# Expert chunks interleaved with the last attention group, one PSUM bank per chunk stage, four routing blocks

### Which function is being tuned?

```python
g = patches @ W1n.T + b1n                       # noisy linear layers, 256 -> 128
h = (g * tanh(softplus(g)) * (patches @ W2n.T + b2n)) @ W3.T + b3 + position_code
a = layernorm(h)                                # attention: distances of q to q
h = h + softmax(100 * scale * -(|q|^2 + |q'|^2 - 2 q.q')) @ v @ W_proj + b_proj
x = layernorm(h)
sel = sigmoid(x @ expert_sel.T)                 # [T, 32]
val, idx = top_k(sel, 2)
h = h + sum_k val_k * (relu(x @ keys[idx_k]) @ values[idx_k])
```

### What does the change do?

- Four blocks of 8 tiles in place of 12, 12 and 8: 48 chunks in place of 40.
- Transposed rows, hidden rows and results of a chunk have one PSUM bank each (0, 4, 2) in place of two; the order in the loop is f_m1(n), f_tp(n+1), f_m2(n) on TensorE and f_h(n), f_xT(n+1), f_y(n), store on ScalarE.
- Chunks 0 to 4 are written out between the pieces of attention group 7; both halves of its scores are made one after the other. The steps of groups 6 and 7 after attention (projection, layer norm, logits, top two) stand next to each other in each engine's order.
- The keys' ring holds 4 chunks in place of 2; keyc, hexT and yb have memory of their own.
- A table (combine_after) says after which chunk each tile is combined; stores of the output go between the loads of chunks.

The diff, cut to its core:

```diff
-    GB = (3, 3, 2)
+    GB = (2, 2, 2, 2)
...
-    LAG = 5
+    KR = 4
+    COMBINE_AT = 18
+    combine_after = []
+    for b in range(BLOCKS):
+        for t in range(BT[b]):
+            at = max(COMBINE_AT, sum(SCH[:b + 1]) + 2)
+            combine_after.append(max(at, combine_after[-1] + 1) if combine_after else at)
+    assert LAST[-2] == GROUPS - 3
     HP = 32
     VW = HD + 1
     VROW = 3 * 2 * VW + 64
     assert L == 64 and D == 128 and HID == 128 and HALVES == 2
     EPS = 1e-5
-    V_BANK, N_BANK, N_BANK_LAST = 6, 5, 7
+    V_BANK = (6,) * (BLOCKS - 2) + (2, 3)
+    N_BANK = (5,) * (BLOCKS - 2) + (1, 5)
+    ROW_BANK, HID_BANK, Y_BANK = 0, 4, 2
+
+    def x2_at(g):
+        return 0 if g == GROUPS - 1 else 1
+
+    def bank_of(g):
+        return 6 if g == GROUPS - 1 else 7
...
-        keyc = arena_b[:, 0:2 * GTOK].rearrange("p (u t d) -> p u t d", u=2, t=GT)
-        o = 3 * GTOK
-        hexT = arena_b[:, o:o + 2 * GTOK].rearrange("p (u t) -> p u t", u=2)
-        o += 2 * GTOK
-        yb = arena_b[:, o:o + 2 * GTOK].rearrange("p (u t d) -> p u t d", u=2, t=GT)
-        experts_end = o + 2 * GTOK
-
+        keyc = sb("keyc", [P, KR, GT, HID])
+        hexT = sb("hexT", [P, 2, GTOK])
+        yb = sb("yb", [P, 2, GT, D])
...
+                for g in range(GROUPS):
+                    if n == combine_after[GT * g + GT - 1] + 4:
+                        store_out(g)
             for g in range(GROUPS):
-                store_out(g)
+                if combine_after[GT * g + GT - 1] + 4 >= CHUNKS:
+                    store_out(g)
...
-                act.activation(xgT[:, n % 2], banks[n % 2][:, :], ACT.Copy).then_inc(S["rowsT_copied"], 1)
+                act.activation(xgT[:, n % 2], banks[ROW_BANK][:, :], ACT.Copy).then_inc(S["rowsT_copied"], 1)
...
-                act.activation(hexT[:, n % 2], banks[2 + n % 2][:, :], ACT.Relu).then_inc(S["hidden_done"], 1)
+                act.activation(hexT[:, n % 2], banks[HID_BANK][:, :], ACT.Relu).then_inc(S["hidden_done"], 1)
...
-                act.activation(yb[:, n % 2].rearrange("p t d -> p (t d)"), banks[4 + n % 2][:, :], ACT.Copy)\
+                act.activation(yb[:, n % 2].rearrange("p t d -> p (t d)"), banks[Y_BANK][:, :], ACT.Copy)\
...
-            e_oT(GROUPS - 1)
-            e_rstd2(GROUPS - 1)
-            e_x2(GROUPS - 1)
-            e_sel(GROUPS - 1)
+            G = GROUPS - 1
+            e_oT(G - 1)
+            for r in range(4):
+                e_exp(G, r)
             f_xT(0)
-            for n in range(CHUNKS):
+            f_h(0)
+            e_oT(G)
+            e_rstd2(G - 1)
+            f_xT(1)
+            f_y(0)
+            store_chunk(0)
+            e_rstd2(G)
+            f_h(1)
+            f_xT(2)
+            e_x2(G - 1)
+            f_y(1)
+            store_chunk(1)
+            e_x2(G)
+            e_sel(G - 1)
+            f_h(2)
+            f_xT(3)
+            e_sel(G)
+            f_y(2)
+            store_chunk(2)
+            f_h(3)
+            f_xT(4)
+            f_y(3)
+            store_chunk(3)
+            f_h(4)
+            f_xT(5)
+            f_y(4)
+            store_chunk(4)
+            for n in range(5, CHUNKS):
+                f_h(n)
                 if n + 1 < CHUNKS:
                     f_xT(n + 1)
-                f_h(n)
-                if n >= 1:
-                    f_y(n - 1)
-                    store_chunk(n - 1)
-            f_y(CHUNKS - 1)
-            store_chunk(CHUNKS - 1)
+                f_y(n)
+                store_chunk(n)
...
+                if g >= GROUPS - 3:
+                    key_copy(g - GROUPS + 3)
...
-            d_ln2(GROUPS - 1)
-            d_ln2_apply(GROUPS - 1)
-            dve.wait_ge(S["ld_exp"], 32)
-            dve.wait_ge(S["qv_in_psum"], GT * GROUPS)
-            key_copy(0)
-            key_copy(1)
-            d_top(GROUPS - 1)
+            G = GROUPS - 1
+            d_o(G, 0)
+            d_route_units(BLOCKS - 2)
+            d_o(G, 1)
+            d_route_slots(BLOCKS - 2)
+            d_etab(BLOCKS - 2)
+            d_ln2(G - 1)
+            key_copy(2)
+            d_ln2(G)
+            d_ln2_apply(G - 1)
+            d_ln2_apply(G)
+            key_copy(3)
+            d_top(G - 1)
+            d_top(G)
+            key_copy(4)
             d_route_units(BLOCKS - 1)
             d_route_slots(BLOCKS - 1)
             d_etab(BLOCKS - 1)
-            for n in range(CHUNKS):
-                if n + 2 < CHUNKS:
-                    key_copy(n + 2)
-                if n >= SCH[0] + LAG:
-                    combine(n - SCH[0] - LAG)
-            for t in range(CHUNKS - SCH[0] - LAG, TILES):
-                combine(t)
+            for n in range(5, CHUNKS):
+                key_copy(n)
+                if n in combine_after:
+                    combine(combine_after.index(n))
+            for t in range(TILES):
+                if combine_after[t] >= CHUNKS:
+                    combine(t)
...
-            for g in range(GROUPS):
-                nxt, old = g + 1 < GROUPS, g >= 1
+            for g in range(GROUPS - 1):
+                nxt, old = True, g >= 1
...
-                if n >= 2:
-                    pe.wait_ge(S["rowsT_copied"], n - 1)
-                for t in range(GT):
-                    mm = pe.transpose(banks[n % 2][:, P * t:P * t + P], xg[:, n % XR, t], ident[:, :])
+                if n == 0:
+                    pe.wait_ge(S["bT_low_copied"], GROUPS)
+                else:
+                    pe.wait_ge(S["rowsT_copied"], n)
+                for t in range(GT):
+                    mm = pe.transpose(banks[ROW_BANK][:, P * t:P * t + P], xg[:, n % XR, t], ident[:, :])
                 mm.then_inc(S["rowsT_in_psum"], 1)
 
             def f_m1(n):
 
                 pe.wait_ge(S["rowsT_copied"], n + 1)
                 pe.wait_ge(S["keys_copied"], GT * (n + 1))
-                if n < 2:
-
-                    pe.wait_ge(S["probs_ready"], 4 * GROUPS)
-                    pe.wait_ge(S["heads_done"], 2 * GROUPS)
-                if n >= 2:
-                    pe.wait_ge(S["hidden_done"], n - 1)
-                for t in range(GT):
-                    mm = pe.matmul(banks[2 + n % 2][:, P * t:P * t + P], keyc[:, n % 2, t], xgT[:, n % 2, P * t:P * t + P],
+                if n == 0:
+                    pe.wait_ge(S["probs_ready"], 4 * (GROUPS - 1) + 2)
+                else:
+                    pe.wait_ge(S["hidden_done"], n)
+                for t in range(GT):
+                    mm = pe.matmul(banks[HID_BANK][:, P * t:P * t + P], keyc[:, n % KR, t], xgT[:, n % 2, P * t:P * t + P],
                                    start=True, stop=True)
                 mm.then_inc(S["hidden_ps"], 1)
 
-            held = {}
-
-            def m2_experts(n):
+            def f_m2(n):
 
                 b, c = block_chunk(n)
                 if c == 0:
                     pe.wait_ge(S["tile_expert_done"], b + 1)
-                _, held[n] = nc.values_load_multi_w_load_instructions(
+                _, experts = nc.values_load_multi_w_load_instructions(
                     etab[0:1, b, c * GT:c * GT + GT], engines=[mybir.EngineType.PE], min_val=0, max_val=E - 1,
                     skip_runtime_bounds_check_because="1 to E of the E experts begin at or before a unit, and d_etab takes one off")
-
-            def f_m2(n):
-
-                experts = held.pop(n)
                 pe.wait_ge(S["hidden_done"], n + 1)
-                if n >= 2:
-                    pe.wait_ge(S["y_copied"], n - 1)
+                if n == 0:
+                    pe.wait_ge(S["ld_exp"], 32)
+                    pe.wait_ge(S["slots_done"], 2 * (BLOCKS - 1))
+                else:
+                    pe.wait_ge(S["y_copied"], n)
                 for t, e in enumerate(experts):
-                    mm = pe.matmul(banks[4 + n % 2][:, P * t:P * t + P], hexT[:, n % 2, P * t:P * t + P],
+                    mm = pe.matmul(banks[Y_BANK][:, P * t:P * t + P], hexT[:, n % 2, P * t:P * t + P],
                                    values_sb[:, bass.ds(e, 1), :].rearrange("p a d -> p (a d)"),
                                    start=True, stop=True)
                 mm.then_inc(S["y_in_psum"], 1)
-            pe.wait_ge(S["ld_exp"], 32)
-            t_ot(GROUPS - 1)
-            t_y(GROUPS - 1)
-            t_x2(GROUPS - 1)
-            t_l(GROUPS - 1)
-            pe.wait_ge(S["heads_done"], 2 * GROUPS)
+
+            G = GROUPS - 1
+            t_ot(G - 1)
+            t_s(G, 0)
+            t_s(G, 1)
+            f_tp(0)
+            t_o(G, 0)
+            t_count(BLOCKS - 2)
+            t_before(BLOCKS - 2)
+            t_first(BLOCKS - 2)
+            t_o(G, 1)
+            t_row(BLOCKS - 2)
+            t_y(G - 1)
+            f_m1(0)
+            t_ot(G)
+            f_tp(1)
+            f_m2(0)
+            t_y(G)
+            f_m1(1)
+            f_tp(2)
+            t_x2(G - 1)
+            f_m2(1)
+            t_x2(G)
+            t_l(G - 1)
```

(86 more changed lines are left out.)

### What does the profiler show before the change?

The page is one execution under the profiler, slowest core; times in us unless marked ns, Lnnn a source line. Parts: engine busy times, 40 slices in busy tenths (PEclk is TensorE's granted clock), DMA queues, the critical chain, the costliest instruction groups (busy, mean ns, idle before and its releaser), DMA issues.

```text
span 331.5 us, 8936 instructions
## 1 busy us (share of the span) xinstructions
PE 255.2 (77%) x3167; PEld 217.2 (66%) x3167; DVE 176.9 (53%) x765; ACT 177.9 (54%) x379; POOL 150.3 (45%) x165
## 2 busy tenths in 40 slices
PE   1799965798999989999777379799998997960000
PEld 0345544677988879898666369799998997950000
DVE  3258898353877878778644553132245542642320
ACT  2279996674776828658121127577665766640000
POOL 5603545200000027773177777700277737777770
PEclk9999997599999999999675659999999999996555
DMA  5999998000000001113411127877899999773221
GB/s 160 386 400 406 404 361 294 1 4 2 4 2 4 4 9 51 60 50 112 114 55 52 53 91 227 263 226 223 239 261 249 237 280 291 203 197 100 74 79 40
DMA packets 60905, 51.97 MB, mean 157 GB/s; under 512 B 4672, under 2 KB 51392, under 8 KB 60608
## 3 DMA queue, kind: packets, MB, share of 16 engines
q1 hardware_dynamic: 35648, 32.53, 29.6%
q10 hardware_dynamic: 21120, 10.49, 10.6%
q0 software_dynamic: 4096, 8.40, 9.1%
HBM read 24.14 MB, written 27.26 MB: 155 GB/s over the span
## 4 chain that ended last, share of the span: by engine, by line
PE 47%; DMA 18%; DVE 10%; POOL 9%; ACT 8%; issue 6%; ACTq 1%; POOLq 0%; DVEq 0%
DMA y_rows<-arena_b 17%; PE bank L973 8%; POOL arena_a L321 7%; PE bank L1101 6%; PE bank L1063 5%; PE bank L1077 5%; PE bank L1012 4%; ACT arena_b L566 3%; PE bank L1116 3%; PE bank L1039 2%; PE bank L1250 2%; PE bank L1029 2%; PE bank L1109 1%; PE bank L1272 1%; PE bank L984 1%
## 5 line engine op out<-in xcount | busy, mean ns | idle before, releaser
L315 POOL DMA_INDIRECT xg_rows<-xn,pos_u x64 | 61.8, 965 | 91.0 <-DVE pos_u L881 72.4
L321 POOL DMA_INDIRECT arena_a<-y_rows,pos_u x64 | 60.9, 951 | 46.5 <-DMA y_rows<-arena_b 23.0
L931 DVE COPY arena_b<-keys_sb 128x128 f32 x160 | 26.7, 235 | 50.8 <-PE bank L1250 49.0
L1250 PE MATMUL bank<-arena_a,arena_b 128*128 128x128 f32 x320 | 44.5, 283 | 7.1 <-ACT arena_a L552 4.6
L1250 PEld LDWEIGHTS bank<-arena_a,arena_b 128*128 128x128 f32 x320 | 39.6, 195 | 10.0 <-ACT arena_a L552 7.1
L1272 PE MATMUL bank<-values_sb,arena_b 128*128 x320 | 42.2, 275 | 0.0
L1272 PEld LDWEIGHTS bank<-values_sb,arena_b 128*128 128x128 f32 x320 | 38.9, 192 | 0.1
L552 ACT ACTIVATE arena_a<-bank 128x512 f32<-128x512 f32 x40 | 23.9, 598 | 25.2 <-PE bank L1250 9.8
L973 PE MATMUL bank<-arena_a,wn_t 128*128 128x512 f32 x64 | 30.5, 626 | 2.3 <-DVE wn_t L624 2.3
L566 ACT ACTIVATE arena_b<-bank 128x512 f32<-128x512 f32 x40 | 24.0, 599 | 13.3 <-DMA y_rows<-arena_b 12.2
L939 DVE SCALAR_TENSOR_TENSOR h<-arena_a,topw,h 128x128 f32<-128x128 f32 x32 | 11.2, 349 | 30.3 <-DMA arena_a<-y_rows,pos_u 30.3
(11 more groups left out here) (139 smaller groups left out, 446.2 us busy)
## 6 DMA issues: line engine op xcount, KB each, us to landing
xg_rows<-zeros SPq DMA_DIRECT2D x40, 256.0 KB, 3.3
arena_a<-xg_rows SPq DMA_DIRECT2D x40, 256.0 KB, 4.3
y_rows<-arena_b ACTq DMA_DIRECT2D x40, 256.0 KB, 4.0
arena_a<-patches_t SPq DMA_DIRECT2D x8, 512.0 KB, 8.4
keys_sb<-keys_t SPq DMA_DIRECT2D x1, 2048.0 KB, 12.8
values_sb<-values_t SPq DMA_DIRECT2D x1, 2048.0 KB, 17.1
tokens_out<-arena_a SPq DMA_DIRECT2D x8, 256.0 KB, 3.8
xg_rows<-xn,pos_u POOLq DMA_INDIRECT x64, 2.2
```

The lines of the kernel that those rows point to most:

```text
L315: pool.indirect_dma_start(xg_dram[b], bass.IndirectOffsetOnAxis(ap=pos_u[:, k, t:t + 1], axis=0), xn[:, t, :], None).then_inc(S[f"scat{b}" ...
L321: pool.indirect_dma_start(yg[:, t % YR, k, :], None, y_dram[block_of(t)], bass.IndirectOffsetOnAxis(ap=pos_u[:, k, t:t + 1], axis=0))\
L931: dve.tensor_copy(keyc[:, n % 2, t:t + 1, :], keys_sb[:, bass.ds(e, 1), :]).then_inc(S["keys_copied"], 1)
L1250: mm = pe.matmul(banks[2 + n % 2][:, P * t:P * t + P], keyc[:, n % 2, t], xgT[:, n % 2, P * t:P * t + P], start=True, stop=True)
```

### How fast was the old version?

| | |
|---|---|
| time, median of 3 runs | 333.09 us (331.93 to 335.84) |
| the profiled execution | 333.28 us, span of its trace 331.5 us |
| TensorE (PE) busy | 255.2 us, 77% of the span |
| VectorE (DVE), ScalarE (ACT), GpSimd (POOL) busy | 176.9, 177.9, 150.3 us |
| relu of a chunk (L559), ScalarE | x40, mean 592 ns |
| gather (L321), GpSimd | x64, mean 951 ns, first start 238.0, last 321.8 |
| store of a chunk, 256 KB | x40, median 4.0 us from issue to landing |
| 230 to 260 us | PE busy 27.82, ACT 19.58, POOL 16.81 us; DMA share 0.89; PE clock 1.00 |
| 160 to 194 us (last attention group, last routing) | PE busy 23.30, DVE 18.47, ACT 5.23 us; PE clock 0.61 |
| 289 to 331 us | PE busy 6.18, DVE 11.25, POOL 25.50 us; PE clock 0.64 |

### What did the forecast say?

The prediction took the last chunk's store, then GpSimd's queue of gathers, as the bound: 193 + 42 x 2.7 + 3.2 = 309.6, plus 4, 15 x 1.25 and 9.7, a span of 342 and 344 us timed, between 331 and 351.

### What happened to the run time?

New time over old: 1.090, so slower.

The changed kernel takes 365.12 us (median of 4 runs, 361.31 to 365.62) against 334.4 us for the kernel before in the same comparison: ratio 1.090, 95% interval 1.080 to 1.101. The change costs about 31 us. The profiled execution has a span of 363.2 us, 31.7 more than before.

The account below looks back on a forecast made before the run.

Parts of the forecast that it names:

- the last store at 309.6 us: End of the chunk loop: 193 + 42 x 2.7 + 3.2 puts the last store at 309.6 us of the span.
- a chunk's own length: End of the chunk loop: 3.2 us added after the 42 turns for one chunk's own length.
- the end is the last store plus 16 gathers: Kernel end: last block's 16 gathers start only after the last store; 4 us to land, 15 x 1.25, then 9.7.
- 48 chunks in place of 40, 43 of them in the plain loop: Chunk stage: blocks of 8 tiles need 12 chunks each; five go inside attention, leaving 43 in the loop against 40.
- 2.7 us a chunk: Chunk loop: one turn put at 2.7 us, from a sum of 2.79 with some overlap, against 2.5 before.
- three pieces from the old trace: Chunk loop: copy of y to ScalarE's next instruction 1.09 us, relu 0.6, second matmuls to their result's copy 1.10; sum 2.79.
- The single banks make the loop serial.: Chunk loop: one bank a stage makes the pieces of a chunk follow each other, 2.79 us summed, 2.7 taken.
- The loop begins, with chunk 5, at about 193: After the last attention group: chunk 5 starts at about 193 us, as the two last chains partly follow each other on VectorE.

### Why was the prediction right in direction and wrong in size?

**Main cause.** The kernel became 31 us slower (365.1 against 334.4) because the chunk stage got longer in two ways, which the early start of five chunks pays for only once. Eight chunks more, since blocks of 8 tiles need 48 chunks in place of 40: with blocks of 12, 12 and 8 tiles put back and all else kept, the changed kernel took 333.4 us, as much as before, and four blocks of 8 in the old kernel, with the combines and four output stores moved to fit, cost it 23 us (359.0 against 335.6). A slower turn of the loop, 3.02 us in place of 2.4 to 2.5: the new order of the loop alone, in the old kernel, cost 20 us (354.3 against 334.8). Each of the two is about as large as what the interleaving earns, together with the single banks and the new placement of the combines: the changed kernel with the old blocks (333.4) is 21 us faster than the old kernel with the new order (354.3), and its first chunk is stored at 173.3 us in place of 203.0. Written as steps: 334.8, with the new order 354.3, with chunks inside attention, single banks and the new placement of the combines 333.4, with four blocks 365.1. What each step is worth depends on the order in which they are taken.

**The step that failed.** The prediction forecast 344 us, with the last store at 309.6 us of the span; it came at 331.2, 21.6 later. The term mis-sized most is the turn of the loop: 2.7 us assumed, 3.02 measured, 13.4 us over 42 turns. The start of the loop was put 5.1 us too early, a chunk's own length 0.5 too short (3.2 against 3.72), and turns longer than the rule, 2.5 us in all, at nothing. Those four make 21.5 of the 21.6. The cause given for the slow turn, the single banks, was wrong as well.

**That the end is the last store plus 16 gathers.** Right. The last store came 34.3 us later and the last gather 31.0 us later. The backlog of gathers that stood between them before, 3.3 us, is gone: GpSimd idled 17.2 us before its last block. The prediction took 4 us from the last store to the first gather; it was 2.9 (331.18 to 334.08), and the end after the last gather took 10.4 in place of 9.7.

**48 chunks in place of 40, 43 of them in the plain loop.** Right, and it is the larger single term by the runs (32 and 23 us against 20 and 19 for the order). That smaller blocks let gathers begin sooner (first at 223.0 in place of 238.0) was worth nothing, because the last block's gathers set the end.

**2.7 us a chunk.** Too small; this was the largest error. The prediction added three pieces from the old trace (copy of y to ScalarE's next instruction, the relu, second matmuls to the copy of their result), 2.79 us, and then took off 0.09 "as some of it should overlap". They are the pieces of a ring, each waiting for the one before, and none overlapped. The trace after has 3.02: from copy of y to relu 1.09 as forecast, from relu to second matmuls 0.74 where 0.6 was taken (the relu's own length, without the way to TensorE), and from second matmuls to copy 1.19 where 1.10 was taken (after a gap of 0.54 us the eight matmuls took 1.15 us, against 1.06 where they follow others without a gap). 42 x 0.32 = 13.4 us.

**"The single banks make the loop serial."** Wrong in the reason. That the pieces of the sum were the right ones was in part luck: the step from the copy of y to ScalarE's next instruction belongs to ScalarE's order and to no bank. With two banks for each stage and the new order the kernel took 366.1 us with a turn of 3.02 us; with two banks in the old kernel the new order gave 3.02 as well; and with single banks in the old order, the combines moved back, TensorE was busy 92% of the loop and a turn took 2.57 us. The pace is set by ScalarE's program order: the relu of the next chunk stands behind the copy of y and the issue of its store, and the copy of y waits for matmuls that wait for this chunk's relu. It is argued from the trace, and not shown by a run, that ScalarE's order and not TensorE's sets it: a ring through TensorE's order (relu, second matmuls, first matmuls of the next chunk, its relu) comes to 2.82 us by an estimate from the traces. So reordering ScalarE alone should win about 0.2 us a turn; the runs that got back to 2.4 to 2.6 us changed both. The Trainium skill, in "PSUM — Partial Sum Buffer", section "Engine vs sequencer instructions", says that ScalarE's queue is strict FIFO; the trace agrees, as in the regular turns the relu starts 1.09 us behind the copy of y while its matmuls had ended 0.23 us earlier. The Trainium skill, in "Perfetto Trace Analysis", section "Identifying Performance Opportunities", reads a gap that repeats on the engine that should be saturated as possibly too little SBUF or PSUM for the next tile. TensorE's gap of 0.54 us repeats in the regular turns here, but two banks left it at 0.54, so in this kernel it was order and not PSUM.

**The loop begins, with chunk 5, at about 193.** Its first matmuls started at 198.12, 5.1 us late. The scores of the last attention group began at 163.76 in place of 160.84: two whole routings lay before it in the attention loop, where the old kernel had finished one and was in the middle of the second. And chunk 5 waited for VectorE, which ended the last routing at 197.29 and copied that chunk's keys up to 198.02: the copy stands behind the routing in its order. How the 5.1 us split between the two was not tested.

**Nothing was foreseen where blocks meet.** In the loop some turns were longer, 4.04, 3.30, 3.37 and 3.74 us at the worst, some 2.5 us in all. The 4.04 and the 3.74 stand where a new block's combines begin: VectorE waited 12.4 and 12.0 us in the first of them with the next keys behind it. With the old order on TensorE and ScalarE, single banks kept, the chunks up to there ran faster but the waits were no shorter (12.5 and 14.3 us), and the same two places became pauses of 9.8 us; that run took 363.4 us and so hid the gain of the better order. Moving the combines four chunks later freed it: 345.9 us.

### What carries over to other kernels?

Before counting buffers, write the engines' program orders side by side and follow one item around: if an engine's step for item n + 1 stands behind a step of item n that needs another engine's answer to its own earlier step, the loop's period is the full sum of that ring, hand-overs included, and more banks do not shorten it. Then look for the next ring below: here, by an estimate, it was only 0.2 us shorter, so that a new order on ScalarE alone would have won little. Smaller batches are not free when each is padded: here four batches in place of three meant 48 units of work for 40, and the gathers that they allowed sooner were not the ones at the end. When a fix of one limit shows no gain, look in the trace for the next wait in program order before giving the fix up.

### What did the runs show that was not expected?

- Most turns of the slower loop are regular to 0.01 us, 3.02 in four kernels (the changed one, with two banks, with the old blocks, and the old kernel with the new order). The faster loops, at 0.85 DMA share (the kernel before, and the old order with late combines), scatter mostly between 2.07 and 4.2 us, and their copies of y wait for stores to land (8.7 us in all in the run with late combines, 12.2 us in the kernel before). The changed kernel had no such waits for stores in the profile's list; its stores landed in 2.2 us (median) against 4.0 before.
- The eight matmuls of a chunk took 1.15 us after an idle gap of 0.54 us and 1.06 where they followed other matmuls, at a granted clock of 1.00 either way.
- In the stretch of the last attention group the granted clock was 0.61 before, with TensorE busy 23.3 of 34 us, and 0.90 with the chunks between its pieces, 30.7 of 34 us busy. Within it the clock still fell to 0.50, the 1.2 GHz level, from 184 to 188 us, where eight matmuls took 2.05 us in place of 1.06; TensorE had waited 1.81 us up to 180.65. No run shows apart what the higher clock earns.
